# A feed-forward layer and a direction layer put into one block

### Which function is being tuned?

```python
# end of the first layer
n2 = _ln(x1, ln2_g, ln2_b)
mlp = jax.nn.gelu(n2 @ w1 + b1, approximate=False) @ w2 + b2
x = x1 + mlp
# direction layer
for j in range(2):
    mask = (adj == j + 1).astype(hid.dtype)
    weight = mask / (jnp.sum(mask, axis=-1, keepdims=True) + EPSILON)
    direct_list.append(jnp.einsum('bnm,bmd->bnd', weight, hid))
out = jnp.concatenate(direct_list, axis=-1)
out = jax.nn.relu(out @ W + b) + residual
return _layer_norm(out, gamma, beta)
```

### What does the change do?

Both layers share one block: the feed-forward's engine programs are handed over as functions and called at the start of the direction layer's. Groups 0 and 1 are turned between the last chunk's inner tiles and its outputs, and their low parts are made after the second output tile. Adjacency tiles 0 and 1 are loaded once the second chunk's first inner tile is done; bias, gamma, beta and the remaining mask load follow after the last output. The memsets come after the last add. The buffers are laid out in another order, so that what is written early does not lie on what is still in use. Only one clean-up of semaphores remains for the two layers.

```diff
+        ps_o = [pb("ps_o1", [P, 2, HALF])]
         ring = [pb(f"ring{i}", [P, HALF]) for i in range(RING)]
-        ps_o = [pb(f"ps_o{i}", [P, 2, HALF]) for i in range(2)]
+        ps_o.insert(0, pb("ps_o0", [P, 2, HALF]))
+        mlp = started.mlp
...
         @block.sync
         def _(sp):
+            started.sync(sp)
+            sp.wait_ge(mlp.h_low, FT + 1)
+            load_adj(0)
+            load_adj(1)
+
+            sp.wait_ge(mlp.out_full, T)
             for dst, src in ((bias_row, bias), (gamma_row, gamma), (beta_row, beta)):
                 sp.dma_start(dst[:], src.partition_broadcast(P)).then_inc(rows_in, 16)
-            load_adj(0)
-            load_adj(1)
+            sp.wait_ge(mlp.w_part, 2)
             sp.dma_start(mask[:, EARLY_MASKS:T, :].bitcast(I32), adj_t[:, EARLY_MASKS:T, :]).then_inc(mask_in, 16)
...
-            act.wait_ge(kind_const_made, 2)
+            started.scalar(act)
             for n in range(NP):
...
-            pe.wait_ge(ones_made, 3)
-            for n in range(NP):
+            def turn_following(pe):
+
+                pe.wait_ge(mlp.x_done, T // 2)
+                for n in range(XB // 2):
+                    turn(n, x_tok, n)
+
+            mlp.turn_following = turn_following
+            started.tensor(pe)
+            for n in range(XB // 2, NP):
                 if n >= RING:
 
                     pe.wait_ge(proj_lo, n - RING + 1)
                 if n < XB:
+                    pe.wait_ge(mlp.x_done, 2 * n + 2)
                     turn(n, x_tok, n)
...
-            dve.memset(kind_const[:, 0:1], -2.0).then_inc(kind_const_made, 1)
...
+            def low_following(dve):
+                for n in range(XB // 2):
+                    low(n)
+
+            mlp.low_following = low_following
+            started.vector(dve)
+            dve.memset(kind_const[:, 0:1], -2.0).then_inc(kind_const_made, 1)
...
-    with nc.cleanup_on_exit(), ExitStack() as ctx:
+    with ExitStack() as ctx:
...
# FeedForward.tensor
+            if c == self.NC - 1:
+                self.turn_following(pe)
             for t in range(CT):
...
# FeedForward.vector
+                if last and t == 1:
+                    self.low_following(dve)
                 if last and 2 * t < EARLY_MASKS:
```

More of the change, by code:

```diff
@@ L612, with direction_layer @@
 PROJECTED_BEFORE = [("Q", 0, 0), ("Q", 0, 1), ("V", 0)]
-def direction_layer(nc, tag, consts, nextT, nextQ, nextV, following, x_tok, x_new, adj, mask, adjT, w_parts, bias, gamma, beta, N):
+def direction_layer(nc, tag, consts, started, nextT, nextQ, nextV, following, x_tok, x_new, adj, mask, adjT, w_parts, bias, gamma, beta, N):
     T = N // P
@@ L643, in direction_layer @@
         y_hi, y_lo = sb("y_hi", [P, T, 2, DV], F32R), sb("y_lo", [P, T, 2, DV], F32R)
+        off = [sb(f"off{j}", [P, T, P]) for j in range(2)]
         adj_sb = [sb(f"adj_sb{j}", [P, T, P], I32) for j in range(2)]
-        off = [sb(f"off{j}", [P, T, P]) for j in range(2)]
         kind1 = [sb(f"kind1_{j}", [P, T, P], F32R) for j in range(2)]
@@ L680, in _, with load_adj @@
         def _(sp):
+            def load_adj(t):
+                sp.dma_start(adj_sb[t % 2][:], adjT[0, t]).then_inc(adj_in[t % 2], 16)
+            started.sync(sp)
[3 more added lines that the diff above has]
+            sp.wait_ge(mlp.out_full, T)
             for dst, src in ((bias_row, bias), (gamma_row, gamma), (beta_row, beta)):
                 sp.dma_start(dst[:], src.partition_broadcast(P)).then_inc(rows_in, 16)
-            def load_adj(t):
-                sp.dma_start(adj_sb[t % 2][:], adjT[0, t]).then_inc(adj_in[t % 2], 16)
-            load_adj(0)
-            load_adj(1)
+            sp.wait_ge(mlp.w_part, 2)
             sp.dma_start(mask[:, EARLY_MASKS:T, :].bitcast(I32), adj_t[:, EARLY_MASKS:T, :]).then_inc(mask_in, 16)
@@ L697, in _ @@
         def _(pool):
+            started.gpsimd(pool)
             pool.wait_ge(rows_in, 16 * 3)
@@ L728, in make_kind2 @@
                 j = t % 2
+                if t == 0:
+                    act.wait_ge(kind_const_made, 2)
                 act.wait_ge(adj_in[j], 16 * (t // 2 + 1))
@@ L807, in aggregate @@
                         if t == 0 and d == 0:
+                            if k == 0:
+                                pe.wait_ge(ones_made, 3)
                             pe.wait_ge(proj_lo, XB + k + 1)
@@ L879, in finish @@
                 dve.bn_aggr(mean_var[:], stats[:]).then_inc(stats_done, 1)
-            for n in range(NP):
+            def low_following(dve):
[4 more added lines that the diff above has]
+            dve.memset(kind_const[:, 0:1], -2.0).then_inc(kind_const_made, 1)
+            dve.memset(kind_const[:, 1:2], 1.0).then_inc(kind_const_made, 1)
+            dve.memset(y_hi[:, :, :, D:D + 1].bitcast(F32), 1.0).then_inc(ones_made, 1)
+            dve.memset(y_hi[:, :, :, D + 1:DV].bitcast(F32), 0.0).then_inc(ones_made, 1)
+            dve.memset(y_lo[:, :, :, D:DV].bitcast(F32), 0.0).then_inc(ones_made, 1)
+            for n in range(XB // 2, NP):
                 if n in KINDS_AT:
@@ L1351, in __init__ @@
         self.attT = sb("attT_hi", [P, DC, P], F32R), sb("attT_lo", [P, DC, P], F32R)
+class Started:
+    def __init__(self, sync, gpsimd, scalar, tensor, vector, mlp):
+        self.sync, self.gpsimd, self.scalar, self.tensor, self.vector, self.mlp = sync, gpsimd, scalar, tensor, vector, mlp
 def heads_and_mlp(nc, tag, consts, x_res, x_new, qT, kT, q_stack, k_stack, qk_in, v, bias, buffers, preload, first_norm, wo, bo,
@@ L1396, in heads_and_mlp, with sync @@
          group_out, raw_done, raw_turned, inv_done, att_done, attT_full, attT_high, attT_low, wo_full, x_done, res_ready) = (sem(n) for n in names.split())
-        block = ctx.enter_context(nc.Block())
-        @block.sync
-        def _(sp):
+        def sync(sp):
             first.sync(sp)
@@ L1421, in _, with gpsimd @@
             mlp.sync(sp)
-        @block.gpsimd
-        def _(pool):
+        def gpsimd(pool):
             first.gpsimd(pool)
@@ L1436, in _, with scalar @@
             mlp.gpsimd(pool)
-        @block.scalar
-        def _(act):
+        def scalar(act):
             def exps(n):
@@ L1488, in _, with tensor @@
             mlp.scalar(act)
-        @block.tensor
-        def _(pe):
+        def tensor(pe):
             def three(out, l_hi, l_lo, r_hi, r_lo, n, last):
@@ L1613, in _, with vector @@
             mlp.tensor(pe)
-        @block.vector
-        def _(dve):
+        def vector(dve):
             def take(n):
@@ L1686, in _ @@
             mlp.vector(dve)
+        return Started(sync, gpsimd, scalar, tensor, vector, mlp)
 FW = 4 * D
@@ L1980, in graph_net @@
         w_dir_parts = [tokens.enter_context(nc.sbuf_tensor(f"w_dir_{part}", [P, 2, DC, D], F32R)) for part in ("hi", "lo")]
-        heads_and_mlp(nc, "heads", consts, x_a, x_b, qT, kT, q_stack, k_stack, qk_in, v, bias, buffers, preload, first_norm, wo0, bo0,
+        started = heads_and_mlp(nc, "heads", consts, x_a, x_b, qT, kT, q_stack, k_stack, qk_in, v, bias, buffers, preload, first_norm, wo0, bo0,
                       fold, w_dir_parts, adj, first, N)
-        xT, qT = ([tokens.enter_context(nc.sbuf_tensor(f"{n}T_{part}", [P, DC, N], F32R)) for part in ("hi", "lo")] for n in "xq")
+        qT, xT = ([tokens.enter_context(nc.sbuf_tensor(f"{n}T_{part}", [P, DC, N], F32R)) for part in ("hi", "lo")] for n in "qx")
         v = [tokens.enter_context(nc.sbuf_tensor(f"v_{part}", [P, T, DV], F32R)) for part in ("hi", "lo")]
-        direction_layer(nc, "dir", consts, xT, qT, v, fold, x_a, x_b, adj, preload.mask, adj_turned, w_dir_parts, b_dir, gamma1, beta1, N)
+        direction_layer(nc, "dir", consts, started, xT, qT, v, fold, x_a, x_b, adj, preload.mask, adj_turned, w_dir_parts, b_dir, gamma1, beta1, N)
         last = [AttentionWeights(nc, tokens, f"att{k}_w", wq3[k], wk3[k], wc3[k], None, bq3[k], bk3[k], None, gamma3[k],
```

### What did one profiled run look like?

The page is one execution under the profiler, slowest core; times in us unless marked ns, Lnnn a source line. Parts: engine busy times, 40 slices in busy tenths (PEclk is TensorE's granted clock), DMA queues, the critical chain, the costliest instruction groups (busy, mean ns, idle before and its releaser), DMA issues. The chain is left out here.

```text
span 478.1 us, 9790 instructions; the slowest of 8 cores (473.5 to 478.1 us)
## 1 busy us (share of the span) xinstructions
PE 439.2 (92%) x3792; PEld 387.6 (81%) x3792; DVE 358.9 (75%) x742; ACT 274.2 (57%) x472; POOL 164.1 (34%) x271
## 2 busy tenths in 40 slices
PE   6897999999999999999889997999989999899993
PEld 5785778788787877889768986899978898889983
DVE  5768999999989967776646876667856878667873
ACT  2328899888988887435154663434444555335461
POOL 2120531011021102120001765246770388704885
PEclk9899999999999999999999999999999999999999
DMA  7499410110129022500062302200000000000010
GB/s 223 108 224 194 113 44 3 46 47 2 45 95 265 8 35 89 175 1 2 13 239 90 100 35 79 56 0 1 0 1 2 0 2 1 0 1 3 22 34 34
DMA packets 18830, 29.08 MB, mean 61 GB/s; under 512 B 3544, under 2 KB 13152, under 8 KB 18784
## 3 DMA queue, kind: packets, MB, share of 16 engines
q1 hardware_dynamic: 18768, 28.46, 20.9%
q10 hardware_dynamic: 16, 0.00, 0.0%
HBM read 21.11 MB, written 1.05 MB: 46 GB/s over the span
## 5 line engine op out<-in xcount | busy, mean ns | idle before, releaser
L1625 DVE CUSTOM_DVE_ANT_0 heads_score<-heads_ps_s,bias_bias 128x1024 f32<-128x1024 f32 x64 | 77.8, 1217 | 9.7 <-PE heads_ps_s L1510 9.7
L1446 ACT ACTIVATE heads_prob<-heads_score,heads_row_min 128x1024 f32<-128x1024 f32 x64 | 73.5, 1148 | 19.4 <-DVE heads_row_min L1625 18.1
L1536 PEld LDWEIGHTS heads_ps_t<-ident,heads_prob 128*128 128x128 f32 x512 | 57.9, 140 | 23.0 <-ACT heads_prob L1446 10.7
L1536 PE MATMUL heads_ps_t<-ident,heads_prob 128*128 128x128 f32 x512 | 68.3, 275 | 7.5 <-DVE heads_attT_lo L1645 2.5
L371 PE MATMUL att_ps_o<-v_hi,att_prob_hi 128*128 128x258 f32 x192 | 56.4, 294 | 3.9 <-DVE att_y L549 2.2
L341 ACT ACTIVATE att_prob<-att_ps_t 128x512 f32<-128x512 f32 x48 | 26.1, 596 | 55.9 <-PE att_ps_t L443 55.9
L958 POOL TENSOR_TENSOR bias_bias<-bias_bias,bias_edges 128x1024 f32<-128x1024 f32 x8 | 19.1, 2391 | 111.2 <-DVE bias_bias L944 111.2
L272 POOL TENSOR_TENSOR att_prob_lo<-att_prob,att_prob_hi 128x256 fp32r<-128x256 f32 x48 | 34.8, 747 | 57.4 <-ACT att_prob_hi L346 57.4
L372 PE MATMUL att_ps_o<-v_lo,att_prob_hi 128*128 128x258 f32 x192 | 54.2, 282 | 0.0
L373 PE MATMUL att_ps_o<-v_hi,att_prob_lo 128*128 128x258 f32 x192 | 54.1, 282 | 0.0
L1510 PE MATMUL heads_ps_s<-k_stack,q_stack 96*128 96x512 f32 x128 | 44.9, 433 | 2.5 <-DVE mask L1098 1.6
(11 more groups left out here) (333 smaller groups left out, 1135.2 us busy)
## 6 DMA issues: line engine op xcount, KB each, us to landing
bias_bias<-adj SPq DMA_DIRECT2D x8, 512.0 KB, 3.4
mask<-adj SPq DMA_DIRECT2D x4, 1024.0 KB, 5.4
dir_adj_sb<-adj_turned SPq DMA_DIRECT2D x8, 512.0 KB, 3.6
k_stack<-mask SPq DMA_DIRECT2D x12, 256.0 KB, 5.9
q_stack<-mask SPq DMA_DIRECT2D x6, 384.0 KB, 7.2
mask<-L_gnn_w SPq DMA_DIRECT2D x2, 1024.0 KB, 9.6
x_a<-x SPq DMA_DIRECT2D x4, 256.0 KB, 5.0
out<-x_a SPq DMA_DIRECT2D x8, 128.0 KB, 1.7
```

Source lines behind the costliest of these rows:

```text
L1446: act.activation(prob[n % 2][:], score[n % 3][:], ACT.Exp, bias=row_min[n % 3][:], scale=-1.0, accum_out=sums[g % 3][:, h:h + 1]).then_inc ...
L1536: mm = pe.transpose(bank("turn", n, k)[:, c * P:(c + 1) * P], prob[n % 2][:, at:at + P], ident[:])
L1625: dve.tensor_tensor_reduce(score[n % 3][:], ps_s[n % 2][:], bias.bias[g % 2][:], 1.0, 3.0e38, ALU.add, ALU.min, row_min[n % 3][:]).then_in ...
```

### What were the times without the change?

| | before |
|---|---|
| median of 3 runs | 481.78 us |
| time of the profiled execution | 479.88 us |
| its span, slowest core | 478.1 us |
| spans of the eight cores | 473.5 to 478.1 us |
| TensorE matmul busy | 439.2 us (92%) |
| VectorE busy | 358.9 us (75%) |
| ScalarE busy | 274.2 us (57%) |
| DMA, mean over the span | 61 GB/s |

### Faster or slower?

Faster: a run takes 0.99% less time than it did.

The changed kernel takes 475.99 us (median of 4 runs, 474.63 to 478.67), against 481.57 us for the kernel before; the ratio is 0.9901, with a 95% interval of 0.9874 to 0.9928, which is 3.5 to 6.1 us of 481.6 us. In a second comparison, on another occasion, it took 475.67 us against 479.86 us, ratio 0.9910 (0.9884 to 0.9936). It is faster, by about 1%. Ratios leave out executions in which one die ran at a lower clock; medians of all runs don't, so a ratio is the better number.

The account below looks back on a forecast made before the run. The prediction took TensorE as full up to the join and nearly always busy after 254 us; join 2.0 us and adjacency 3.0 us made a lead of 5.0 us, forecast 477.0 us, 8 times in 10 within 474.6 and 479.6 us.

Parts of the forecast that it names:

- The join, 2.0 us: Between last output matmul and first projection: eight transposes move ahead of the outputs, projections start about 2.0 us earlier.
- The adjacency, 3.0 us: ScalarE's 3.01 us wait for the first adjacency tiles at 245.65 us goes, as their loads move into 215 to 233 us.
- The mask load, "has until about 244.6 us": At the direction layer's start: the remaining mask load has until about 244.6 us to land.
- VectorE's spare of 0.3 us: During the outputs: two added low parts of 0.69 us on VectorE fit with about 0.3 us to spare.
- The lead carried to the end: After 254 us: TensorE is busy 25.47 of 26 us, nothing later depends on the join, the 5.0 us lead stays.
- The strongest way to the other side: Low parts push last adds behind outputs, mask load lands late, semaphore clearing gives back the lead: 483 us; no own chance.

### Why the prediction held, and where a step was off

**The main cause.** The gain is two waits that are gone, and they go together: ScalarE's wait for the first two adjacency loads, and TensorE's wait between the last output and the first projection. The larger part is the adjacency: with its two loads alone put back behind the last output, the kernel took 479.06 us, ratio 0.9983 to the kernel before, where the changed one has 0.9901 and 0.9910. Some 3.5 to 4 us of the 4.3 to 4.8 us hang on issuing the loads in the feed-forward, where DMA moved 1 GB/s before the change. The shorter join alone is nearly waited away, as ScalarE's wait for the adjacency grows from 3.01 to 4.67 us on the slowest core. The early loads with the old waits at the join, in one block, gave 477.34 us (0.9933), against 478.96 us (0.9981) with those waits and late loads: taken in this order the loads bring 2.3 us. The join's finer waits bring the rest; in the traces that is 0.87 us on every core, while the intervals of the ratios overlap.

**The predicted time.** 477.0 us was forecast, 4.8 us under the 481.78 us then known, while its two terms, 2.0 and 3.0 us, add up to 5.0 us; the medians fell by 5.6 and 4.2 us and the ratios mean 4.8 and 4.3 us. The range of 474.6 to 479.6 us holds both medians.

**The join, 2.0 us.** The forecast took 4.04 us between last output and first projection down to 1.1 us, at the price of 0.98 us for eight transposes moved ahead of the outputs. Measured from the last Gelu, the first projection came 2.22 us earlier on the median core; the outputs ended 0.87 us later and the rest of the join took 0.94 us. The forecast did say that transposes are moved, not removed, but it did not say what then closes the gap. It is not the early turning, on which the forecast spent 0.98 us of its sum. With all sixteen transposes behind the outputs the first projection came only 0.14 us later and the kernel took 475.12 us. The block's end is worth 1.21 us, and 0.87 us come from each group waiting for its own two tiles instead of for the last add and the memsets. So the size was right and the account of it incomplete.

**The adjacency, 3.0 us.** The mechanism was right: the chain from the first kind 2 to the last low part took 8.54 us before and 8.54 us after. One reading was wrong: the forecast has these loads behind a mask load. In the kernel before, their two issues come first, at 236.42 us on core 2, behind the three rows of bias, gamma and beta, and the mask load at 237.38 us follows. They were late because they were issued at the join and landed only after 9.2 and 10.0 us, and the sum does not hang on the order. The size was that of one core. The forecast read ScalarE's wait of 3.01 us on core 2, the slowest of the profiled execution; over the eight cores it was 0.2 to 3.0 us, and the first kind 2 came 3.90 us earlier after the last Gelu on the median core, of which 2.22 us are the join's. So the term is 1.7 us on the median core and 3.0 us on the worst. Since the slowest core is the metric, and in the kernel before the two cores that waited 3.0 and 2.9 us had the longest spans (478.1 and 477.9 us, against 473.5 to 476.2 us), most of the 3.0 us counts; the whole lead is 3.9 us at the median (30.62 to 26.71) and 4.5 us from slowest to slowest (32.03 to 27.55).

**The mask load, "has until about 244.6 us".** That is 8.9 us after the first projection, and this step missed on one of the traces. On core 1 the first mask could be made only 10.6 us after it (244.20 against 233.62), as the load needed 10.1 us from its issue; VectorE waited 1.55 us and the last low part came 0.84 us late. In that trace four of the eight cores waited and two were held, the other by 0.5 us; in a second trace of the same kernel none was held. The forecast gave the load no landing time of its own, though the trace of before showed one of 12.0 us on core 2, where the mask followed the adjacency.

**VectorE's spare of 0.3 us.** The forecast let two more low parts fit among the outputs with 0.3 us to spare, and they did: VectorE stood idle for 0.27 us before the last add.

**The lead carried to the end.** The forecast let nothing behind the join give the lead back. So it was: 31.1 us before and 31.2 us after from the last low part to the end of the sums, and overlapping ranges behind. The strongest way to the other side, adds pushed behind the outputs and semaphore clearing that gives the lead back, did not come about. The mask load's lateness did, for under 1 us on two cores of one trace.

### What carries over to other kernels?

When a join between two stages gets shorter, look up what the next stage waits for second: here a load issued at the join, and leaving it there took back nearly all (ratio 0.9983 against 0.9901). Give each group a wait on just the tiles it reads before moving work across the join; here the finer waits brought 0.87 us, the moved transposes 0.14 us. And where the slowest core is the metric, read a DMA wait on every core: 0.2 to 3.0 us stood on eight cores that did the same work.

### What did the runs show of the hardware?

**Neighbouring cores and the landing of loads.** With the two adjacency loads (512 KB each) issued at the join by all cores, within 3 us of one another on their own timelines, one core of each pair 0-1, 2-3, 4-5, 6-7 got its loads 1.0 to 3.3 us later than the other (mean of its two loads), in each of the three kernels that issue them there. With the loads alone put back behind the last output:

```profile
core 2 of [0, 1, 2, 3, 4, 5, 6, 7], span 477.2 us
...
DMA to landing us min/median/max: 9.1/9.6/10.2
```

```profile
core 3 of [0, 1, 2, 3, 4, 5, 6, 7], span 474.7 us
...
DMA to landing us min/median/max: 6.9/7.3/7.6
```

Which of the two was late changed from run to run: 1, 2, 5, 7 in the kernel before, 1, 2, 4, 6 with the loads alone put back, 0, 2, 4, 7 with loads and waits put back. In eleven of the twelve pairs it was the core whose own timeline had reached the last Gelu later. Issued in the feed-forward, the same loads landed in 3.1 to 6.0 us on all cores. The rates show how uneven it can be. In the kernel before, on core 3 and then on core 2 (each window on its core's own timeline; the last column is GB/s):

```profile
238.00:240.00 2.00, 2.00 (x10) 1.65 (x9) 0.89 (x2) 1.00 (x2) 0.00 (x0) 1.00 1.00 407
240.00:242.00 2.00, 2.00 (x11) 1.65 (x10) 1.29 (x2) 1.97 (x3) 0.00 (x0) 1.00 1.03 422
```

```profile
238.00:240.00 2.00, 2.00 (x10) 1.66 (x9) 1.35 (x4) 0.86 (x2) 0.00 (x0) 1.00 0.24 68
240.00:242.00 2.00, 2.00 (x10) 1.66 (x9) 1.33 (x2) 0.60 (x1) 0.00 (x0) 1.00 0.17 56
```

From 244 to 248 us, when the two adjacency loads and the mask load of core 3 had landed (the last at 243.7 us), core 2 moved 399 and 397 GB/s. The difference is not always so large: with the loads alone put back, core 2 moved 213, 321 and 260 GB/s and core 3 205, 369 and 363 GB/s from 238 to 244 us. The Trainium skill's HBM Reference, section Specifications, states that the two cores of a domain share its bandwidth, about 358 GB/s for each when both stream. The pairing agrees with the sharing; the 407 and 68 GB/s are no even shares. That the sharing makes the loads late is argued from the pattern and was not tested with one core of a pair silent.

**The clock after a wait.** With the loads alone put back, TensorE on core 2 stood idle for 3.46 us before 247.65 us. The granted clock was 1.00 (2.4 GHz) ahead of the gap and is 0.50 (1.2 GHz) in the window behind it:

```profile
244.00:246.00 2.00, 0.19 (x1) 0.00 (x0) 0.69 (x1) 1.91 (x2) 0.00 (x0) 1.00 0.69 281
246.00:248.00 2.00, 0.35 (x1) 0.35 (x2) 1.10 (x2) 2.00 (x4) 0.00 (x0) 0.88 0.38 92
248.00:250.00 2.00, 2.00 (x6) 1.52 (x6) 1.39 (x3) 1.97 (x4) 0.00 (x0) 0.50 0.58 221
250.00:252.00 2.00, 2.00 (x14) 1.90 (x13) 1.91 (x4) 1.93 (x4) 0.00 (x0) 0.76 0.67 215
252.00:254.00 2.00, 1.83 (x15) 1.62 (x15) 0.58 (x1) 0.25 (x1) 0.00 (x0) 1.00 0.15 55
```

A projection matmul took 0.63 us there instead of 0.39 us. The Trainium skill's page TensorE: Matmul & The Clock Gate, section "Part 1: The HAM clock gate", lists the idle engine at half rate, 1.2 GHz; the trace agrees. On this core it cost nothing, as the low parts on VectorE set the end of that stretch: from the first kind 2 to the last low part it took 8.52 us, as elsewhere.

On core 5 of the same execution it did cost. TensorE was busy 1.65 and 1.11 us of the two windows from 244 to 248 us, with no idle time over 0.69 us, and then the clock fell while TensorE worked on the sums, whose pace it sets:

```profile
246.00:248.00 2.00, 1.11 (x5) 0.69 (x5) 1.85 (x4) 1.22 (x2) 0.00 (x0) 1.00 0.75 223
248.00:250.00 2.00, 2.00 (x11) 2.00 (x12) 0.00 (x0) 0.00 (x0) 0.00 (x0) 0.55 0.13 47
250.00:252.00 2.00, 2.00 (x12) 2.00 (x12) 0.03 (x1) 0.07 (x1) 0.00 (x0) 0.60 0.00 0
```

A matmul of the sums took 0.42 us there instead of 0.28 us, and from the last low part to the end of the sums it was 32.5 us, against 30.9 to 31.2 us on the other seven cores. Core 5 was not the slowest, so this execution's time does not hold the 1.4 us; whether other executions lose some of theirs that way is not shown. Nor does one idle time tell whether the clock falls: core 4 stood idle for 2.68 us and kept 1.00, core 1 for 2.62 us and fell to 0.50. In both traces of the changed kernel all eight cores had 1.00 from 234 to 258 us.

**How far apart the cores arrive.** The last Gelu starts between 219.2 and 223.95 us across all cores and kernels, though the engines' programs differ ahead of it only in the place of two loads (and the changed kernels in their buffer layout). This spread of 4.7 us is as large as the whole gain, and is why the events above are counted from the last Gelu and not from the start of the span.
